# Early keys and values in idle banks, the mask from quarters, a normalisation that adds, and new orders of issue

### What is the reference?

```python
# cross-attention (16 heads of 8), keys and values from the first 64 rows of ctx
qw = q @ Wq + bq;  kw = k @ Wk + bk;  vw = v @ Wv + bv
logits = einsum('bqhd,bkhd->bhqk', qh, kh) * scale
attn = softmax(where(causal, logits, -inf));  x = x + (attn @ vh) @ Wo + bo
...
# linear attention
q_p = elu(einsum('bhnd,hdf->bhnf', q, proj)) + 1.0      # k_p alike
kv = einsum('bhnf,bhnd->bhfd', k_p, v)
attn = einsum('bhnf,bhfd->bhnd', q_p, kv) / (q_p . sum(k_p) + 1e-8);  x = x + attn @ W_out.T + b_out
...
# feed-forward, fp4(...) rounds each block of 16 to FP4 and scales back
h = silu(fp4(x) @ fp4(w_gate).T) * (fp4(x) @ fp4(w_up).T);  x = x + fp4(h) @ fp4(w_down).T
```

### Which lines change?

Keys and values of pairs 0 and 1 (tiles 0 to 3) are projected into FA and LA. The causal mask, which is added to the scores by a product with the identity in bf16, is made from four products of 64x64 quarters of the identity in place of two of 128x128. The first tile's second block of keys is made by VectorE. GpSimd negates the mean and adds it where it subtracted, and the columns that hold its statistics are kept apart, so that waits ahead of the statistics change. The lists of all engines are reordered, the numbers of fillers too (at the start 32 became 27, at the end 37 became 45).

```diff
+EARLY = 2
+        def k_bank(p):
+            return FA if p < EARLY else XA
+        def v_bank(p):
+            return LA if p < EARLY else XA
...
             def rstd(p, of, mv, rs):
                 pool.wait_ge(sem[of + "_mv"], p + 1)
-                pool.tensor_tensor(rs[:, 0, :], mv[:, :, 1], eps_col.to_broadcast([P, 2]),
+                free(of, p)
+                pool.tensor_scalar(rs[:, 0, :], mv[:, :, 0], -1.0, None, ALU.mult)
+                pool.tensor_tensor(rs[:, 2, :], mv[:, :, 1], eps_col.to_broadcast([P, 2]),
                                    ALU.add).then_inc(sem[of + "_pre"], 1)
...
-                    last = pool.tensor_scalar(dst[:, s, :], xall[:, 2 * p + s, :], mv[:, s, 0:1], rs[:, 1, s:s + 1],
-                                              ALU.subtract, ALU.mult)
+                    last = pool.tensor_scalar(dst[:, s, :], xall[:, 2 * p + s, :], rs[:, 0, s:s + 1], rs[:, 1, s:s + 1],
+                                              ALU.add, ALU.mult)
...
             def x_kblk(t):
-                for b in range(2):
+                for b in range(2 if t else 1):
...
             def x_k(p):
-                take("XA", "x_kT", p + 1)
-                pe.matmul(XA[:, 0:2 * P], Wk, cT[:, tiles(p), :, :].rearrange("p t b k -> p (t b k)"),
+                take("FA" if p < EARLY else "XA", "x_kT", p + 1)
+                pe.matmul(k_bank(p)[:, 0:2 * P], Wk, cT[:, tiles(p), :, :].rearrange("p t b k -> p (t b k)"),
...
             def x_scores(t):
-                for g in range(2):
-                    pe.matmul(bank[:, 512 * g:512 * g + 512], identb[:, :],
-                              maskb[:, :].unsqueeze(1).to_broadcast([P, HP, S]), start=True, stop=True)
+                for b in range(2):
+                    for g in range(2):
+                        pe.matmul(bank[half[b], 512 * g:512 * g + 512], identb[half[g], half[g]],
+                                  maskb[half[g], :].unsqueeze(1).to_broadcast([S, HP, S]), start=True, stop=True)
...
             def stats(p, of, raw, mv):
-                dve.wait_ge(sem[read[0]], read[1])
+                dve.wait_ge(sem[of + "_pow"], p)
...
+            def x_kblk_first():
+                dve.wait_ge(sem["x_kT"], 1)
+                dve.tensor_tensor(kblk[:, 0, 1, :, :], kT[:, 0, S:2 * S].unsqueeze(1).to_broadcast([P, HP, S]),
+                                  hm8.unsqueeze(2).to_broadcast([P, HP, S]), ALU.mult).then_inc(sem["x0_kblk"], 1)
...
 # the start of TensorE's list
-            busy_first(14); x_k(0); busy_first(2); x_v(0); busy_first(3); x_inT(0); busy_first(2); x_q(0)
-            busy_first(2); x_k(1); x_scores(0); x_v(1); x_scores(1); x_inT(1); busy_first(2); x_k(2); o_bias()
+            busy_first(8); x_k(0); x_v(0); x_k(1); x_inT(0); x_v(1); x_q(0); busy_first(2); x_scores(0)
+            x_scores(1); o_bias(); x_k(2); busy_first(2); x_k(3); busy_first(1); x_probT(0); x_inT(1)
...
 # the start of GpSimd's list
-            x_rstd(0); x_kblk(0); x_rstd(1); x_norm(1); x_kblk(1); x_kblk(2); x_kblk(3); x_rstd(2); x_norm(2)
-            x_res(0); x_kblk(4); x_rstd(3); x_res(1); x_norm(3); x_kblk(5); l_rstd(0); l_norm(0); x_kblk(6)
-            x_rstd(4); x_kblk(7); x_norm(4); x_rstd(5); l_low(0); w_round(); w_back(); x_norm(5); x_res(2)
+            x_rstd(0); x_kblk(0); x_kblk(1); x_rstd(1); x_kblk(2); x_kblk(3); x_norm(1); x_res(0); x_rstd(2)
+            x_norm(2); x_kblk(4); w_round(); l_rstd(0); l_norm(0); x_kblk(5); x_rstd(3); x_res(1); x_norm(3)
+            w_back(); l_low(0); x_kblk(6); x_rstd(4); l_rstd(1); x_norm(4); l_norm(1); x_kblk(7); x_res(2)
...
 # the end of TensorE's list
-            f_gate(11); l_oT(15); f_up(11); l_o(7); f_hqT(9); busy_last(3); f_xqT(6); busy_last(1); l_anT(7)
-            f_gate(12); l_out(7); f_gate(13); f_down(4); busy_last(2); f_up(12); f_up(13); f_hqT(10)
-            busy_last(3); f_hqT(11); busy_last(3); f_xqT(7); busy_last(2); f_gate(14); f_gate(15); busy_last(3)
-            f_down(5); busy_last(2); f_up(14); f_up(15); f_hqT(12); busy_last(5); f_hqT(13); busy_last(3)
-            f_down(6); busy_last(8); f_hqT(14); f_hqT(15); busy_last(2); f_down_last(14); f_down_last(15)
+            l_o(7); f_up(12); f_gate(13); l_anT(7); busy_last(2); l_out(7); f_hqT(10); f_up(13); busy_last(2)
+            f_hqT(11); busy_last(2); f_down(5); busy_last(18); f_xqT(7); busy_last(2); f_gate(14); f_gate(15)
+            busy_last(2); f_up(14); f_up(15); f_hqT(12); busy_last(1); f_hqT(13); busy_last(2); f_down(6)
+            busy_last(13); f_hqT(14); busy_last(1); f_hqT(15); f_down_last(14); f_down_last(15)
```

More of the change, by code:

```diff
@@ L118, in perceiver @@
         xmv = sb("xmv", [P, 2, 2])
-        xrs = sb("xrs", [P, 2, 2])
+        xrs = sb("xrs", [P, 3, 2])
         xn = sb("xn", [P, 2, D])
@@ L135, in perceiver @@
         lmv = sb("lmv", [P, 2, 2])
-        lrs = sb("lrs", [P, 2, 2])
+        lrs = sb("lrs", [P, 3, 2])
         ln = sb("ln", [P, 2, D])
@@ new lines, in _ @@
+            w_back(); l_low(0); x_kblk(6); x_rstd(4); l_rstd(1); x_norm(4); l_norm(1); x_kblk(7); x_res(2)
+            x_rstd(5); x_res(3); x_kblk(8); x_norm(5); l_low(1); l_rstd(2); l_norm(2); x_kblk(9); x_rstd(6)
+            l_res(0); x_res(4); x_norm(6); x_kblk(10); l_low(2); f_rstd(0); f_norm(0); q_divide(0, "qx")
+            x_rstd(7); q_round(0, "qx"); x_kblk(11); l_rstd(3); l_norm(3); l_res(1); x_res(5); x_res(6)
+            x_kblk(12); l_rstd(4); l_norm(4); x_norm(7); l_low(3); f_rstd(1); q_divide(0, "qh"); f_norm(1)
@@ new lines, in _ @@
+            x_kblk(13); q_round(0, "qh"); q_divide(1, "qh"); l_res(2); q_round(1, "qh"); l_low(4); l_res(3)
+            l_rstd(5); q_divide(1, "qx"); l_norm(5); q_round(1, "qx"); f_rstd(2); f_norm(2); x_kblk(14)
+            q_divide(2, "qx"); l_res(4); l_low(5); x_res(7); q_divide(2, "qh"); q_round(2, "qx")
+            q_round(2, "qh"); l_rstd(6); x_kblk(15); l_norm(6); q_divide(3, "qh"); q_round(3, "qh"); l_low(6)
+            f_rstd(3); f_norm(3); q_divide(4, "qh"); q_divide(3, "qx"); q_round(4, "qh"); q_round(3, "qx")
@@ new lines, in _ @@
+            q_divide(5, "qh"); q_round(5, "qh"); l_rstd(7); l_norm(7); f_rstd(4); f_norm(4); l_res(5)
+            q_divide(4, "qx"); l_res(6); q_divide(6, "qh"); q_round(4, "qx"); q_round(6, "qh")
+            q_divide(7, "qh"); l_low(7); q_round(7, "qh"); f_rstd(5); q_divide(8, "qh"); f_norm(5)
+            q_round(8, "qh"); q_divide(5, "qx"); q_round(5, "qx"); q_divide(9, "qh"); l_res(7); q_round(9, "qh")
+            f_rstd(6); f_norm(6); q_divide(6, "qx"); q_round(6, "qx"); q_divide(10, "qh"); q_divide(11, "qh")
@@ L428, in _ @@
+            q_round(10, "qh"); q_round(11, "qh"); f_rstd(7); q_divide(12, "qh"); q_round(12, "qh")
+            q_divide(13, "qh"); q_round(13, "qh"); q_divide(14, "qh"); q_round(14, "qh")
         @block.tensor
@@ L469, in x_v @@
                 context(p)
-                take("XA", "x_v", p + 1)
+                take("LA" if p < EARLY else "XA", "x_v", p + 1)
                 for n in range(4):
                     for o in range(2):
-                        last = pe.matmul(XA[half[o], S * n:S * n + S], cT[:, 2 * p + n // 2, n % 2, :],
+                        last = pe.matmul(v_bank(p)[half[o], S * n:S * n + S], cT[:, 2 * p + n // 2, n % 2, :],
                                          Wv[:, S * o:S * o + S], start=True, stop=True)
@@ new lines, in _ @@
+            x_scores(1); o_bias(); x_k(2); busy_first(2); x_k(3); busy_first(1); x_probT(0); x_inT(1)
+            busy_first(3); x_q(1); x_probT(1); x_scores(2); x_inT(2); x_scores(3); x_o(0); busy_first(4)
+            x_onT(0); busy_first(2); x_out(0); busy_first(1); x_probT(2); x_v(2); x_probT(3); x_q(2)
+            busy_first(2); x_scores(4); l_inT(0); x_o(1); l_v(0); x_scores(5); x_onT(1); l_qk(0); x_out(1)
+            busy_first(2); x_v(3); w_T(0); x_k(4); x_probT(4); x_inT(3); x_probT(5); x_q(3); w_T(1); x_scores(6)
@@ new lines, in _ @@
+            w_T(2); l_feature(0, 0); x_o(2); l_inT(1); l_feature(0, 1); l_feature(0, 2); l_v(1); x_scores(7)
+            l_feature(0, 3); l_feature(0, 4); x_onT(2); l_kvT(0); l_feature(0, 5); x_inT(4); l_kv(0)
+            l_feature(0, 6); l_qk(1); x_out(2); l_kvT(1); l_feature(0, 7); l_feature(0, 8); x_v(4); x_probT(6)
+            l_kv(1); x_q(4); l_inT(2); l_feature(0, 9); x_inT(5); x_scores(8); l_qk(2); x_k(5); l_feature(1, 0)
+            l_oT(0); l_feature(1, 1); x_q(5); l_oT(1); x_inT(6); l_feature(1, 2); x_probT(7); l_feature(1, 3)
@@ new lines, in _ @@
+            l_o(0); x_scores(9); x_k(6); l_feature(1, 4); l_anT(0); l_feature(1, 5); x_o(3); l_out(0)
+            l_feature(1, 6); l_feature(1, 7); l_kvT(2); x_probT(8); l_v(2); l_kv(2); l_feature(1, 8); x_onT(3)
+            x_probT(9); l_kvT(3); x_out(3); l_feature(1, 9); x_scores(10); x_o(4); l_kv(3); l_feature(2, 0)
+            f_xqT(0); l_feature(2, 1); x_onT(4); l_oT(2); x_scores(11); l_oT(3); l_inT(3); l_feature(2, 2)
```

(120 more changed lines are left out.)

169 lines of the change are left out of this document (27 added, 142 removed).

### What did one profiled run look like?

One profiled execution on the slowest core, in us unless ns is written; L12 is line 12 of the kernel. 1 busy time (PEld: TensorE's weight loads), 2 busy tenths in 40 slices (PEclk: granted clock), 3 DMA queues, 4 the chain that ended last, 5 costly groups with the idle time before them and its releaser, 6 DMA issues.

```text
span 277.9 us, 8080 instructions
## 1 busy us (share of the span) xinstructions
PE 250.0 (90%) x2992; PEld 174.5 (63%) x2992; DVE 228.5 (82%) x448; ACT 181.2 (65%) x302; POOL 200.7 (72%) x269
## 2 busy tenths in 40 slices
PE   8899996799999999999999999998996898976783
PEld 3355573577776866767885686686773586552453
DVE  5679878945888878999899997867799999789793
ACT  2367656469788978887887799685884767321111
POOL 3897799994771797367799389794839878893880
PEclk9999999869999999999999999999999999999999
DMA  7900001300310320310022031004204000000001
GB/s 229 401 33 2 4 2 42 76 0 0 85 33 2 70 50 20 68 31 2 4 50 67 12 79 30 4 21 94 60 21 94 4 5 19 2 0 19 21 1 38
DMA packets 8566, 12.45 MB, mean 45 GB/s; under 512 B 1872, under 2 KB 4816, under 8 KB 8400
## 3 DMA queue, kind: packets, MB, share of 16 engines
q1 hardware_dynamic: 8240, 11.62, 15.4%
q10 hardware_dynamic: 288, 0.33, 0.4%
HBM read 4.60 MB, written 1.05 MB: 20 GB/s over the span
## 4 chain that ended last, share of the span: by engine, by line
PE 44%; POOL 23%; DVE 13%; issue 12%; ACT 5%; DMA 1%; POOLq 0%; DVEq 0%; ACTq 0%
POOL kblk L319 5%; PE LF L569 5%; PE LA L585 4%; PE LA L603 3%; PE LF L574 3%; PE XS L500 3%; PE LA L615 3%; PE XS L490 3%; PE XA L513 2%; POOL xn L278 2%; PE FA L671 2%; PE FA L649 2%; POOL hy L374 2%; POOL hy L369 2%; ACT ebuf L837 2%
## 5 line engine op out<-in xcount | busy, mean ns | idle before, releaser
L837 ACT ACTIVATE ebuf<-LF 128x1024 f32<-128x1024 f32 (+1 forms) x74 | 61.6, 844 | 14.9 <-PE LF L569 10.9
L1011 DVE SCALAR_TENSOR_TENSOR kp<-ebuf,LF 128x1024 f32<-128x1024 f32 (+1 forms) x38 | 37.3, 985 | 9.2 <-ACT ebuf L837 6.8
L1011 DVE SCALAR_TENSOR_TENSOR qp<-ebuf,LF 128x1024 f32<-128x1024 f32 (+1 forms) x36 | 35.0, 977 | 6.3 <-ACT ebuf L837 6.0
L319 POOL TENSOR_TENSOR kblk<-kT,con 128x512 f32<-128x512 f32 x32 | 32.7, 1048 | 5.0 <-ACT kT L779 3.5
L569 PE MATMUL LF<-pst,st 128*128 128x512 f32 x60 | 24.5, 476 | 1.1 <-DVE pst L1165 0.5
L690 PE MATMUL LF<-idle 128*128 128x512 bf16 x69 | 21.0, 422 | 1.0 <-POOL idle L399 1.0
L358 POOL TENSOR_TENSOR hy<-fh,hsc 128x352 f32<-128x352 f32 x15 | 11.8, 788 | 13.7 <-DVE hsc L1056 13.7
L574 PE MATMUL LF<-st,pst 128*128 128x256 f32 x112 | 21.4, 311 | 0.0
L875 ACT ACTIVATE hqT<-FA 128x384 f32<-128x384 f32 x14 | 6.8, 489 | 21.1 <-PE FA L666 21.0
L795 ACT ACTIVATE prob<-prob 128x1024 f32<-128x1024 f32 x16 | 16.9, 1058 | 4.1 <-DVE prob L976 4.0
L513 PEld LDWEIGHTS XA<-vb,probT 128*64 128x64 f32 x512 | 16.1, 141 | 4.4 <-issue 3.0
(11 more groups left out here) (192 smaller groups left out, 669.3 us busy)
## 6 DMA issues: line engine op xcount, KB each, us to landing
st<-high SPq DMA_DIRECT2D x64, 64.0 KB, 2.0
st<-low SPq DMA_DIRECT2D x32, 64.0 KB, 2.0
kp<-in_stacked SPq DMA_DIRECT2D x1, 1024.0 KB, 9.5
out<-xall SPq DMA_DIRECT2D x7, 128.0 KB, 1.8
xall<-in_x SPq DMA_DIRECT2D x1, 768.0 KB, 6.0
cT<-in_ctxT SPq DMA_DIRECT2D x1, 768.0 KB, 7.4
wcat<-in_ffn SPq DMA_DIRECT2D x1, 576.0 KB, 10.3
ws<-in_w SPq DMA_DIRECT2D x1, 384.0 KB, 4.0
```

What stands on the lines that cost most here:

```text
L319: pool.tensor_tensor(kblk[:, s, b, :, :], kT[:, p % 2, P * s + S * b:P * s + S * b + S].unsqueeze(1).to_broadcast([P, HP, S]), hm8.unsquee ...
L837: act.activation(e, banks, ACT.Exp, scale=1.0 / E).then_inc(sem["l_e"], 1)
L1011: dve.scalar_tensor_tensor(out=dst[:, 512 * units[0]:512 * units[0] + 512 * len(units)], in0=e, scalar=E, in1=banks, op0=ALU.min, op1=ALU. ...
```

### How fast was the old version?

| | |
|---|---|
| median of three runs | 279.05 us |
| profiled execution | 279.66 us |
| span of its trace | 277.9 us |
| TensorE busy | 250.0 us (90%), 21.0 us of it fillers |
| VectorE busy | 228.5 us (82%) |
| GpSimd busy | 200.7 us (72%) |
| ScalarE busy | 181.2 us (65%) |
| chain of waits, shares of the span | TensorE 44%, GpSimd 23%, VectorE 13%, issue 12%, ScalarE 5% |

### Faster or slower?

Run time went down by 3.9%.

The changed kernel took 267.9 us (median of four runs, 267.6 to 269.51), the kernel before beside it 278.95 us. The ratio is 0.9607 (0.9555 to 0.9658): 3.9% or 11 us faster. The forecast had been 273.6 us, with a range from 268.5 us. The profiled execution took 267.6 us, its span is 265.8 us against 277.9 us.

A forecast was written before the change was run, and what follows sets the result against it. TensorE was taken to set the pace from 70 us on, with GpSimd fuller from 35 to 70 us. Sum: 279.05 - 3 (mask) - 1.5 (head) - 1 (tail) = 273.6 us, range 268.5 to 279.0.

The forecast's parts named there:

- TensorE sets the pace in the middle: From 70 us on: TensorE busy 69.45 of 70 us at full clock, no other engine above 61 us.
- the fuller engine: From 35 to 70 us: GpSimd, with 30.36 us, called fuller; TensorE works 30.67 of 35 us at clock 0.90.
- The normalisation that adds: GpSimd's 800 ns normalisations, two a pair: adding the negated mean might save some tenths less the new negation; counted 0.
- The reordering outside the tail: The reordering other than the output product's move: counted as 0 to 1 us, less in part by 18 fillers.
- The danger that was named: Ramp: weight rounding ahead of tile 5's key blocks idles TensorE, lowers its clock; about 281 us; slower 0.09.
- The mask: Mask products, 16 tiles: 0.59 to an estimated 0.3 us a tile; 4 to 5 us leave TensorE, 3 us counted.
- The head: First scores, at 12.74 us, come 2 us earlier through other banks and VectorE's help; 1.5 us counted.
- The tail: Last but one pair's second output product, 259.90 to 262.08 us, goes before the last gates: 1 us.
- The 18 fillers that were feared: Fillers queued ahead of the last transposes, expected to lessen in part the other reordering's 0 to 1 us.

### Why the forecast missed

The direction was right; the size was half of what came: 5.5 us forecast, 11 us measured, and the time fell below the range. The main cause of the 11 us is a pair, not a part: new lists that keep the cheaper steps on the path where each one counts. The changed code with the old lists gained 0.7% (ratio to the kernel before 0.9932). The new lists with the subtraction, the whole mask and the single bank put back gained nothing (1.0039). Both together gained 3.9% (0.9607). The largest single share in the new lists is GpSimd's add: with the subtraction put back the kernel took 275.0 us, 7.4 us more by the ratios.

**TensorE sets the pace in the middle: right.** It works 69.67 of the 70 us from 70 us on, 69.45 us before. For the stretch from 35 to 70 us the forecast called GpSimd the fuller engine, with 30.36 us; TensorE had 30.67 us there. It holds only from 45 to 60 us, with 14.51 us against 11.07 us.

**The normalisation that adds was counted as 0: this step failed.** The forecast said that it might save some tenths, and took the small negation off. An instruction went from 800 to 447 ns, and two of them stand between VectorE's statistics and TensorE's transposes each time that a pair is normalised. With the subtraction put back the new lists lose 0.6 to 1.0 us more with each pair from 1 to 6, and TensorE waits 2.1 us for layer l's normalisation from 60 to 246 us, which is not in its list of waits in the changed kernel. GpSimd is busy 45.75 of the 70 us from 70 us on in the kernel before, an engine with slack; the latency of its step was on the path all the same. Of the 6.9 us between the two spans 2.6 us are there before the first pair leaves layer l. Part of that is TensorE's clock, 0.93 from 20 to 45 us with the subtraction and 1.00 with the add; how much wasn't separated. Nor could the saving be priced from the instruction alone: in the old lists the same 44 times 0.35 us, with all the rest of the changed code, brought 1.9 us. What held it back there is only in part known: in that kernel the clock was 0.66 from 45 to 60 us (0.79 before) and 0.86 from 204 to 216 us (1.00 before).

**The reordering outside the tail was counted as 0 to 1 us: failed as well.** With the changed code the old lists measured 0.9932 and the new ones 0.9607, 9.1 us; the tail is 3 us of it. In the kernel before, GpSimd's rounding of the weights and VectorE's stacked projections ran at the same time; the second rounding step took 4.57 us and the projections 4.22 us, against 2.64 and 2.26 us in the changed kernel. TensorE worked 11.07 of the 15 us from 45 us on and ran at 1.2 GHz until about 61 us. After the change it works 14.03 us at the full clock. The Trainium skill, page "SBUF — State Buffer", section "Who interferes with whom", says that a VectorE instruction with two inputs in SBUF and a GpSimd instruction that reads SBUF exclude each other. The trace agrees: the projections started at 46.60 us, 2.08 us before the first rounding step ended, and took 1.96 us longer; the second rounding step started at 48.75 us, 2.07 us before the projections ended, and took 1.93 us longer. With the changed code in the old lists the ramp's hole is still there (clock 0.66 from 45 to 60 us), so that the lists closed it. But no one place was shown to do so: with the work on the weights and the projections moved in the kernel before, the collision and the low clock at 54 us were gone, and the kernel got 2.6% slower.

**The danger that was named was real, but not for this kernel.** The forecast's way to the slow side was the rounding ahead of the key blocks, which starves TensorE in the ramp. Moved there in the kernel before it did just that: TensorE worked 19.57 of 25 us from 20 us on, at a clock of 0.86. In the changed kernel the rounding stands as early (25.98 us), and TensorE works 22.20 of the same 25 us, 23.83 us before, but at the full clock. Whether the rounding costs a part of that 1.6 us wasn't tried; after 45 us it is more than made up.

**The mask was counted as 3 us: right, or nearly.** The forecast had 4 to 5 us leave TensorE and counted 3 us as gain. From the start of a tile's mask to the start of its scores 0.53 us became 0.21 to 0.25 us, 4.5 to 5.1 us in 16 tiles. With the whole mask put back the time rose by 2.0 us by the ratios (intervals overlap), the span by 2.7 us and TensorE's busy time by 2.4 us (244.7 to 247.1 us). The lag grew from 1.1 us at pair 0 to 2.7 us at pair 4 and not after that; the last tile's scores start at 158.7 us, before pair 4 leaves layer l.

**The head was counted as 1.5 us: its path was wrong.** With keys and values in other banks and VectorE's help the forecast had the scores 2 us earlier. They start 1.5 us earlier, and most of that is lost in front of VectorE, which is clearing a buffer: its first maximum is 0.4 us earlier. In the old lists the same code has the scores 2.3 us earlier and the maximum 0.9 us. With one bank put back under the new lists the kernel is 3.0 us slower by the ratios, twice what was counted, but the intervals touch. And the bank is not all that this changes: its head has TensorE at half speed (scores of 1.92 us in place of 1.05 us). With one bank, whole mask and subtraction together the clock was granted at 0.50 from 10 to 14 us and the scores start at 15.93 us. That the other banks let the new lists do with fewer fillers is a reading of this; what they are worth in the old lists wasn't measured.

**The tail was counted as 1 us: too small.** From the last addition of layer l to the end the span was 30.8 us (247.1 to 277.9) and is 27.5 us (238.3 to 265.8). All the kernels traced fall in two groups: 27.5 to 28.3 us with the new lists, whichever part of the code was put back, and 30.4 to 30.8 us with the old ones. So 3 us of the tail belong to the lists, whatever the code. The step named, the output product moved ahead of the last up products, is a part of it; how much wasn't tried by itself. The 18 fillers that were feared end 1.7 us before the transposes behind them can start.

### What carries over to other kernels?

An engine with slack in its busy share can still have its latency on the path of a saturated one: ask what stands between its input and the step that waits, and count the instruction once per round. When a change brings cheaper steps and new fixed lists together, price neither by itself: here the lists were worth nothing without the steps and the steps 0.7% without the lists, and one block of work moved by hand into tuned lists cost more than it freed. An idle stretch of the trace with a lowered clock was a sign here that another order would do better, but the nearest suspect was not enough of a change.

### What did the hardware show?

- GpSimd's tensor_scalar with subtract and then multiply on 128x128 float32 took 801 ns, with add and then multiply 448 ns. In its tensor_tensor the two don't differ: 2.61 us for an add and 2.64 us for a subtract of 128x1152.
- Four bf16 products of 64x64 by 512 columns in disjoint quarters of the array held TensorE for 0.21 to 0.25 us until the next product started; two of 128x128 by 512 columns held it for 0.53 us.
- A GpSimd instruction of two columns can be held as well: the negation of a mean took 2.16 us at 31.85 us, beside VectorE's 2.26 us of stacked projections, and 0.23 us at 37.99 us.
- In the changed kernel, with 8 fillers at the start in place of 14, the first key product took 1.19 us (at 4.96 us); before, at 6.48 us, 0.59 us. The profile lists a clock of 1.00 for both stretches, so that in the first 10 us the durations tell more than that column.
